# Two Strassen passes: where gated rows, first products, turns and kernel rows stand in a step

**Profile.** The page is one execution under the profiler, slowest core; times in us unless marked ns, Lnnn a source line. Parts: engine busy times, 40 slices in busy tenths (PEclk is TensorE's granted clock), DMA queues, the critical chain, the costliest instruction groups (busy, mean ns, idle before and its releaser), DMA issues. The chain is left out here.

```text
span 2642.2 us, 50583 instructions
## 1 busy us (share of the span) xinstructions
PE 2367.7 (90%) x15202; PEld 2183.7 (83%) x15203; DVE 1363.0 (52%) x2115; ACT 773.2 (29%) x1143; POOL 986.3 (37%) x723
## 2 busy tenths in 40 slices
PE   8968888898989777887778799999999997999999
PEld 6858888898989777877778688888888877999998
DVE  4337665757576666666665312111211115777776
ACT  3113232323232334333333211111111113444443
POOL 2024444435444233333333705023410005666665
PEclk9979899999999888888889899999999998999999
DMA  4243343333334244344344534434433327777775
GB/s 170 89 117 110 105 125 108 122 113 124 121 109 141 81 134 135 118 130 128 105 131 141 176 118 128 134 114 140 127 95 95 95 81 240 256 257 262 254 259 193
DMA packets 221501, 375.44 MB, mean 142 GB/s; under 512 B 25427, under 2 KB 143764, under 8 KB 217620
## 3 DMA queue, kind: packets, MB, share of 16 engines
q1 hardware_dynamic: 161124, 251.76, 30.1%
q10 hardware_dynamic: 54704, 105.92, 12.1%
q0 software_dynamic: 5632, 17.24, 1.9%
HBM read 250.35 MB, written 124.49 MB: 142 GB/s over the span
## 5 line engine op out<-in xcount | busy, mean ns | idle before, releaser
L1921 PE MATMUL p_x<-w_hi,x_hi 128*128 x1040 | 405.8, 390 | 15.6 <-DVE x_lo L1874 15.6
L1922 PE MATMUL p_x<-w_lo,x_hi 128*128 x1040 | 405.5, 390 | 0.0
L1923 PE MATMUL p_x<-w_hi,x_lo 128*128 x1040 | 405.5, 390 | 0.0
L1879 DVE COPY x_out<-p_x 128x512 f32<-128x512 f32 x65 | 44.9, 691 | 394.7 <-PE p_x L1923 394.7
L1921 PEld LDWEIGHTS p_x<-w_hi,x_hi 128*128 128x128 f32 x1040 | 195.9, 188 | 56.6 <-issue 15.8
L1545 PE MATMUL p_x<-t_hi,m_hi 128*128 128x256 f32 x768 | 220.9, 288 | 18.0 <-issue 8.3
L1223 DVE TENSOR_TENSOR x_lo<-x_raw,x_hi 128x1024 fp32r<-128x1024 f32 x109 | 188.1, 1739 | 93.0 <-ACT x_hi L1039 92.8
L1922 PEld LDWEIGHTS p_x<-w_lo,x_hi 128*128 128x128 f32 x1040 | 195.9, 188 | 40.8
L1923 PEld LDWEIGHTS p_x<-w_hi,x_lo 128*128 128x128 f32 x1040 | 195.8, 188 | 40.7
L1546 PE MATMUL p_x<-t_lo,m_hi 128*128 128x256 f32 x768 | 219.3, 286 | 0.0
L1547 PE MATMUL p_x<-t_hi,m_lo 128*128 128x256 f32 x768 | 219.0, 285 | 0.0
(11 more groups left out here) (372 smaller groups left out, 6468.8 us busy)
## 6 DMA issues: line engine op xcount, KB each, us to landing
x_raw<-xt_dram SPq DMA_DIRECT2D x124, 512.0 KB, 4.1
x_raw<-x_dram SPq DMA_DIRECT2D x132, 256.0 KB, 2.8
x_dram<-x_out ACTq DMA_DIRECT2D x130, 256.0 KB, 3.1
x_dram<-x_out ACTq DMA_DIRECT2D x64, 512.0 KB, 5.9
x_sb<-x_dram SPq DMA_DIRECT2D x64, 512.0 KB, 5.1
out_dram<-out_sb ACTq DMA_DIRECT2D x64, 512.0 KB, 2.7
t_raw<-kpad_dram SPq DMA_DIRECT2D x64, 384.0 KB, 3.7
t_raw<-kpad_dram SPq DMA_DIRECT2D x64, 320.0 KB, 4.4
```

The costliest lines, as they stand in the source:

```text
L1921: pe.matmul(out, x_hi[:, k, :], hi, start=(k == 0), stop=False)
L1922: pe.matmul(out, x_hi[:, k, :], lo, start=False, stop=False)
L1923: last = pe.matmul(out, x_lo[:, k, :], hi, start=False, stop=(k == KB - 1))
```

**Old kernel.**

| What | Value |
|---|---|
| median of three runs | 2647.13 us |
| profiled execution: its time, and its span | 2643.72 us, 2642.2 us |
| busy in the span: TensorE, VectorE, ScalarE, GpSimd | 2367.7, 1363.0, 773.2, 986.3 us |
| 400 to 600 us (first pass): TensorE busy, VectorE busy, granted clock | 182.12 us, 125.41 us, 0.94 |
| 1000 to 1200 us (second pass): the same | 151.03 us, 137.07 us, 0.88 |
| 1400 to 2200 us (L2): the same | 759.18 us, 179.67 us, 0.97 |
| TensorE's wait for turned ranks (L1610 <- L1271) | 16.3 us, 16 times |
| TensorE's wait for the low parts of x in first products (L1595 <- L1223) | 15.2 us, 14 times |

**Computes.**

```python
x = x + L0(x)   # x W0^T plus gated low-rank experts (top 2 of 8, softmax)
x = x + L1(x)   # x W1^T + b plus the low-rank adapter A, B of each sequence
x = x + L2(x)   # x W2[adapter_ids]^T
x = x + L3(x)   # convolution with K = 2 Re(Ct @ exp(dtA * arange(1024))), masked by length
```

**Change tried.** Nothing is computed otherwise; instructions change places in the lists of the engines. In TensorE's list of a step, last ranks and the first half of the first products go behind P3, the second half goes behind R11 and R12, the turned ranks to the end of the step, and the kernel rows of the second pass behind P4. In VectorE's list the gated rows go ahead of x's low parts, and in the second pass the angles ahead of B11's low part and the tables and c22's mix ahead of B22's. ScalarE does the waves ahead of T2. GpSimd splits the last block of A (split_ba) behind T3. In memory gh takes the place of s_x, s_u and s_p under the matrix, so that the wait for the whole matrix moves from ScalarE to VectorE. Cut to its core:

```diff
         stage = sb("x2_out", [P, 2, TB // 2, KH, STEPS])
+        gh = sb("gh", [P, 4, TOK], F32R)
         s_x = sb("s_x", [P, 2, SB])
...
-        gh = sb("gh", [P, 4, TOK], F32R)
         m_raw_a = nc.alloc_sbuf_tensor_at("m_raw_a", [P, KB, OH], F32, offset=late)
...                                       GpSimd, first pass
                     add_t2(t + 1, t)
-                    split_ba(t + 1)
                     split_pa(t + 1, 1)
                     add_t3(t + 1, t)
+                    split_ba(t + 1)
...                                       ScalarE, first pass
-                act.wait_ge(m_ready, 8)
...
                     keep_p(t, 0)
+                    keep_u(t, 0)
                     t_hi_part(t + 1, T1)
-                    keep_u(t, 0)
+                    t_hi_part(t + 1, T2)
+                    x_hi_part(t + 1, B22, (group_done, group(t, "P3")))
                     tokens_lo(t + 1, 0)
-                    t_hi_part(t + 1, T2)
                     tokens_lo(t + 1, 1)
-                    x_hi_part(t + 1, B22, (group_done, group(t, "P3")))
...                                       ScalarE, second pass
                     keep_u(u, 1)
+                    waves(j)
                     if n is not None:
                         t_hi_part(n, T2)
                         x_hi_part(n, B22, (group_done, group(u, "P3")))
-                    waves(j)
...                                       VectorE, first pass
+                dve.wait_ge(m_ready, 8)
...
                     x_lo_part(t + 1, B12)
+                    gated(t)
                     x_lo_part(t + 1, B21)
-                    gated(t)
                     x_lo_part(t + 1, B11)
                     b_lo(t)
+                    t_lo_part(t + 1, T1, reader=T2)
                     ranks1(t)
+                    x_lo_part(t + 1, B22)
                     take_tokens(t + 1, 0)
                     take_tokens(t + 1, 1)
-                    t_lo_part(t + 1, T1, reader=T2)
-                    x_lo_part(t + 1, B22)
                     c22_mix(t)
+                    c11(t)
+                    c12(t)
                     take_tokens(t + 1, 2)
                     take_tokens(t + 1, 3)
-                    c11(t)
-                    c12(t)
...                                       VectorE, second pass
                         x_lo_part(n, B21)
-                        x_lo_part(n, B11)
                     b_lo(u)
                     k_angles(j)
                     if n is not None:
+                        x_lo_part(n, B11)
                         t_lo_part(n, T1, reader=T2)
-                        x_lo_part(n, B22)
                     k_tables(j)
                     c22_mix(u)
+                    if n is not None:
+                        x_lo_part(n, B22)
...                                       TensorE, both passes
                     product("P1", p_x, *of_x(B11), start=True)
-                    if t is not None:
+                    if t is not None and not new:
                         turn_gates(t)
...
                     product("P6", p_x, *of_t(T2), start=False)
-                    if t is not None:
-                        last_ranks(t)
-                    if ahead:
-                        first_products(t + 1, 0)
...
                     product("P3", p_y, *of_x(B22), start=False)
+                    if t is not None:
+                        if new:
+                            turn_gates(t)
+                        else:
+                            last_ranks(t)
+                    if ahead:
+                        first_products(t + 1, 0)
+                    if t is not None and new:
+                        last_ranks(t)
...
                     product("P7", p_x, *of_t(T3), start=False)
-                    if ahead:
-                        first_products(t + 1, 1)
-                        turn_ranks(t + 1)
-                    if j is not None:
-                        kernel_rows(j)
...
                     ranks(0, 1, p_y)
+                    if ahead:
+                        first_products(t + 1, 1)
...
                     product("P4", p_x, *of_t(T4), start=False)
+                    if j is not None:
+                        kernel_rows(j)
                     pe.wait_ge(c22_out, u + 1)
                     ranks(2, 1, p_w, start=True)
                     ranks(2, 0, p_x)
+                    if ahead:
+                        turn_ranks(t + 1)
```

More of the change, by code:

```diff
@@ L1454, in _ @@
                 take_tokens(0, 3)
+                t_lo_part(0, T1, reader=T2)
                 m_sum_part(0, "S3")
-                t_lo_part(0, T1, reader=T2)
+                m_lo_part(0, 3)
+                t_lo_part(0, T3)
+                t_lo_part(0, T2, reader=T4)
+                m_lo_part(0, 4)
                 gates(0)
[L1458 to L1464, removed]
+                m_lo_part(0, 5)
+                m_lo_part(0, 6)
                 c_lo_part(0)
                 t_lo_part(0, T4)
+                dve.wait_ge(m_ready, 8)
                 def step(t):
                     x_lo_part(t + 1, B12)
+                    gated(t)
                     x_lo_part(t + 1, B21)
-                    gated(t)
                     x_lo_part(t + 1, B11)
                     b_lo(t)
+                    t_lo_part(t + 1, T1, reader=T2)
                     ranks1(t)
+                    x_lo_part(t + 1, B22)
                     take_tokens(t + 1, 0)
                     take_tokens(t + 1, 1)
-                    t_lo_part(t + 1, T1, reader=T2)
-                    x_lo_part(t + 1, B22)
                     c22_mix(t)
+                    c11(t)
+                    c12(t)
                     take_tokens(t + 1, 2)
                     take_tokens(t + 1, 3)
-                    c11(t)
-                    c12(t)
                     t_lo_part(t + 1, T3)
```

**Estimate beforehand.** It took the order of work on four engines in a Strassen step as the bound, TensorE stopping for VectorE's late operands. Second pass 105 us, first pass 50, start 5: 2647 less 160, about 2487 us, range 2425 to 2565.

**Outcome.** Faster: a run takes 2.6% less time than it did.

The changed kernel takes 2576.19 us (2575.16 to 2577.65, four runs) beside 2645.82 us of the kernel before in the same runs: a ratio of 0.9741, with a 95% interval of 0.9724 to 0.9759. That is faster by 69.6 us, less than half of the 160 us forecast, and outside the range. Its profiled execution has a span of 2573.6 us.

A forecast was written before the change was run, and what follows sets the result against it.

The forecast's parts named there:

- The direction: Whole kernel: faster than the kernel before, chance 0.93; within 0.3% 0.03, slower 0.04.
- the size of the first pass: First pass: waits for gated rows and turned ranks leave TensorE, 3 us a step, 50 us in all.
- The sum of the forecast: Whole kernel: gains of both passes and the start, 2647 less 160, about 2487 us.
- The start: Start of the kernel: free of the wait for the matrix, it gives some 5 us.
- the term of the second pass: Second pass: the kernel rows' wait leaves TensorE's path, a step takes 29.5 to 30 us, 6.5 less, 105 in all.
- two rivals that were tried: Second pass, from the experiments: store's landing in a ring, 1.7 to 3 us a step; collisions with GpSimd's additions, 3 to 4.
- The way to a slower kernel: First pass: A's later load holds T4 and P6 about 8 us in each of 16 steps; about 2740 us, slower 0.04.
- The other half of that case: Second pass, in the slower case: it gains only 2 us a step for want of VectorE time.

**Why the prediction was wrong.**

- **The direction was right, and so was the size of the first pass, but that size came out in part by luck.** The forecast was that TensorE's waits for the gated rows and the turned ranks, 2.8 us in a step, would leave with the lower clock behind them: 3 us a step and 50 us in all. Measured: 2.9 us a step, and 45.2 us for the kernel with only the second pass put back. Those waits did leave: the first is gone, and the second fell from 16.3 to 1.3 us. But TensorE now stops 31.1 us ahead of P3 and 15.5 us ahead of P6 for copies (s_p and s_x) that ScalarE makes late, so that its stops between 240 and 850 us fell only from 58.7 to 49.0 us. More came from the clock of the first products, which stood behind the waits that left: in that stretch they took 154.9 us before, from each start to the next without the stops, and 123.8 us after, and the longest matmul among them went from 645 to 353 ns. P3, at the lower clock behind its new stop, takes some 0.8 us a step more. The sum of the forecast had put the new stops at nothing and left 0.2 us a step for the clock.
- **The start was forecast 5 us shorter and isn't.** The first outputs (ScalarE's c21) come at 255.01 us, at 253.18 before.
- **The step that failed is the term of the second pass: 6.5 us a step, 105 us.** It was taken from 7.5 us of TensorE's wait for the kernel rows less what VectorE would still cost, and came to 1.8 us a step; the second pass gives 25.5 us (2601.7 us with its lists put back, 2576.19 with them changed). The prediction named the next link, c22's mix, a VectorE addition that reads p_x before the last product, P4, may add to it; but it took VectorE to reach the mix almost in time. P4 starts 4.4 us late in 14 of the 16 steps, since the mix stands in VectorE's list behind the angles and the tables, the same work that the kernel rows had waited for. TensorE's stop moved from the kernel rows to P4, and P4 then ran its 24 matmuls at the lower clock, 2.2 us more; with 1.1 us at P7 for the copy s_u of ScalarE, that is 7.7 us of the new step beside the 7.5 us, and the restart behind it, that went.
- **The main cause of the small gain, 69.6 us and not 160, is the order of VectorE's list in the second pass, and it is shown.** With only c22's mix put ahead of T1's low part and the tables the kernel took 2548.08 us and P4's wait fell from 63.8 to 12.5 us. More was held back by the place of one other call: the change had put the low part of B11, a quadrant of x, behind the angles. The load of the next B11, and behind it in one queue those of the other three quadrants, are held until that low part is done, and with the mix moved ScalarE stood 70.3 us for x (in the 13 waits between 890 and 1330 us). With both calls moved (the mix first, B11's low part back where it had been) the kernel took 2520.65 us, and a step of the second pass 30.03 us. The 29.5 to 30 us that were forecast for a step are about what the change brings with these two calls at other places, 55.5 us less than with them where they are.
- **Of two rivals that were tried one is small, and the other is a part of the cause.** With memory of their own for the kernel rows, so that nothing waits for the landing of their store, the kernel took 2564.09 us, and the mix came 0.7 us sooner in a step (23.93 us behind the last outputs of the step before, as a median, and 24.58 in the changed kernel). With GpSimd's additions cut into quarters, so that VectorE's instructions wait less for them, it took 2547.54 us, but P4 kept 57.3 of its 63.8 us. That is about the gain of the mix put first alone, so VectorE's collisions with GpSimd are a true part of its list's length; yet with the two calls moved, the angles were as stretched as ever and the step was 30.03 us.
- **The way to a slower kernel came, but cost 3.1 us a step and not 8.** The fear was that the load of A, started later, would hold T4's addition and with it P6. GpSimd's wait for that load grew from 215.6 to 239.2 us, and ScalarE's wait for T4's addition in the first pass from 10.8 to 84.6 us. In the step at 540 us the rest can be followed: T4's addition ends at 539.0 us, ScalarE makes T4's high part, then B12's, and comes to s_x at 541.1 us, on which P6 waits 1.4 us; the last quadrant of x, whose load is issued behind that addition, holds ScalarE 2.5 us more, and P3 waits 2.1 us for s_p. Over the pass these are the 15.5 and 31.1 us above, 6.1 of them in the last step. This is read from the trace; no run put the split of A back. The other half of that case, a second pass that gains only 2 us a step, came true with 1.8 us.

What stays open is how the rest of a 30 us step divides, above the 25 us of its 208 matmuls at the higher clock: 36.8 us of waits for s_u, behind T1's high part on ScalarE, are the largest wait there. No run moved B11's low part alone, and none cut GpSimd's additions in the kernel with both calls moved, so what each would give there isn't shown.

**What to carry to other kernels.**

A wait taken out of one place of an in-order list is worth only the distance to the next instruction that needs the same engine: look up what stands ahead of that one in the other engine's list, by its own timeline, and move the urgent call (here a mix of 0.7 us) ahead of the work that was waited for, not only the waiter behind it. An operation that frees a buffer (here B11's low part) is urgent too, though nobody waits for its result: the next load, and all loads behind it in that queue, start from it. Add to a stop what the lower clock behind it costs: here 2.2 us on 4.4.

**What the runs showed of the hardware.**

Three VectorE products of two SBUF tiles took 0.69 us in all where they met no addition of GpSimd, and 4.95 us where they met two, of 2.58 and 2.49 us: the two that met one ended 0.15 us behind it (over the changed kernel the products have a median of 2380 ns and a least one of 277 ns). With the additions cut into quarters of 0.7 to 1.0 us the three took 1.66 us. The Trainium skill, SBUF — State Buffer, section "SBUF: two separate sides", says that a VectorE instruction with two SBUF inputs and a GpSimd instruction that reads SBUF contend for one shared pair of ports, an exclusive lock held for the whole instruction. The traces agree: the delay shrinks with the length of GpSimd's instruction.

After a stop of 4.37 us P4's matmuls came 0.21 us apart, where those just ahead of the stop came 0.12 us apart: TensorE had fallen to the lower of its two levels, and its mean granted clock from 1000 to 1200 us was 0.90 with the stop, and 0.96 in the kernel with mix and B11's low part ahead. The Trainium skill, TensorE: Matmul & The Clock Gate, section "What's actually happening", names 1.2 and 2.4 GHz as the two states. As an estimate from these figures, 256 columns take 0.213 us at 1.2 GHz and 0.107 us at 2.4 GHz: the slow spacing agrees, and the fast one is a little longer.
